# Recurrence gates as seven block products in place of eight, with the left projection moved ahead of the second gates

## The diff under test

For each tile the halves of Wa and Wi along k (10 blocks each) and the halves of u in k and in tokens form a 2 x 2 by 2 x 2 product, C11 and C12 being the two token halves of Wa's tile, C21 and C22 those of Wi's. The new form computes it with seven products M1 to M7 of 10 matmuls each (`rec_blk`). DVE builds three sums of weight blocks and one in place for each tile (`rec_s_ops`), four sums of u blocks once for each pass (`rec_t_ops`), and combines the products (`rec_quad_dve`); ACT copies M1 out of PSUM. In pass 1 the left projection and its GELU stand between the Wr projection and the gates, so the scan's result is multiplied by it tile by tile. The exponent of twice log a is taken on ACT and no longer by a square on DVE. The first column block of Wo comes through the ring, six of its token tiles run all of k but the last block ahead of the last scan, and the bias is added to x while Wo runs and not during the left projection. The load of x by token and the other blocks of Wo still start after the last scan.

```diff
+        e.wait_ge(S["pL"], KH)
+        e.dma_start(out=self.BOB, in_=self.d_bo[0:1, :].to_broadcast([128, D])).then_inc(S["BO"], 16)
         e.wait_ge(S["dSC"], 40)
...
+        xk = self.d_xk.rearrange("(t p) n -> p t n", p=128)
+        ys = YS[:].rearrange("p (t n) -> p t n", n=D)
         for c in range(4):
...
+            cs = slice(c * H2, (c + 1) * H2)
+            e.dma_start(out=ys[:, :, cs], in_=xk[:, :, cs]).then_inc(S["XK%d" % c], 16)
...
             rec += [("Wr%d" % ci, "pR", p * KH + ci + 1) for ci in range(KH)]
+            if p == 1:
+                rec += [("Wl%d" % ci, "pL", ci + 1) for ci in range(KH)]
             for ci in range(KH):
-                rec += [("Wa%d" % ci, "pA", p * 40 + 2 * ci + 1), ("Wi%d" % ci, "pA", p * 40 + 2 * ci + 2)]
-        rec += [("Wl%d" % ci, "pL", ci + 1) for ci in range(KH)]
+                rec += [("Wa%d" % ci, "rM2", p * KH + ci + 1), ("Wi%d" % ci, "rM4", p * KH + ci + 1)]
+        rec += [("Wo0_%d" % j, "pO", 8) for j in range(4)]
...
-        e.wait_ge(S["pA"], 80)
         e.wait_ge(S["dSC"], 40)
...
+        for c in (1, 2):
             for j in range(2):
                 o = O_U + (c % 2) * 10240 + j * 5120
                 e.dma_start(out=self.bg(o, 5120), in_=self.src("Wo%d_%d" % (c, j))).then_inc(S["WO%d" % (c % 2)], 16)
...
-            if ci < 4:
-                e.wait_ge(S["aRI"], 77 + ci)
-            else:
-                e.wait_ge(S["dLR"], ci - 3)
-            for k in range(KD):
-                mm = wr_mm(b, P[ci % 4], k)
-            mm.then_inc(S["pL"], 1)
-        HB = 20480
-        for u in range(32):
+                        e.wait_ge(S["aL"], ci - 3)
+                    for k in range(KD):
+                        mm = wr_mm(b, P[ci % 4], k)
+                    mm.then_inc(S["pL"], 1)
+            self.rec_quads_pe(e, rec_piece, p)
+        wo0 = [rec_piece() for _ in range(4)]
+
+        def wo_mm(u, k):
             c, t = divmod(u, 8)
             pb = P[(u % 6) // 2][:, (u % 2) * H2:(u % 2) * H2 + H2]
+            ho = 20480 + k * TW + t * 128
+            if c == 0:
+                w = RING[:, wo0[k // 5] + (k % 5) * H2:wo0[k // 5] + (k % 5 + 1) * H2]
+            else:
+                w = UH[:, (c % 2) * 10240 + k * H2:(c % 2) * 10240 + (k + 1) * H2]
+            return e.matmul(pb, UH[:, ho:ho + 128], w, start=(k == 0), stop=(k == KH - 1))
+
+        for u in range(6):
+            if u == 0:
+                e.wait_ge(S["aSG"], 4 * 39)
+            if u == 4:
+                e.wait_ge(S["aSG"], 4 * 39 + 1)
+                e.wait_ge(S["rU2"], 40)
+            for k in range(KH - 1):
+                if u == 0:
+                    e.wait_ge(S["dSC"], KH + k + 1)
+                wo_mm(u, k)
+        e.wait_ge(S["dSC"], 40)
+        for u in range(6):
+            wo_mm(u, KH - 1).then_inc(S["pO"], 1)
+        for u in range(6, 32):
+            c, t = divmod(u, 8)
             if t == 0:
-                e.wait_ge(S["WO%d" % (c % 2)], 32 * (c // 2 + 1))
-            if u == 0:
-                e.wait_ge(S["dLR"], 17)
-            if u >= 6:
-                e.wait_ge(S["dO"], u - 5)
+                e.wait_ge(S["WO%d" % (c % 2)], 64 if c == 3 else 32)
+            e.wait_ge(S["dO"], u - 5)
             for k in range(KH):
-                if u == 0 and k >= 17:
-                    e.wait_ge(S["dLR"], k + 1)
-                ho = HB + k * TW + t * 128
-                wo = (c % 2) * 10240 + k * H2
-                mm = e.matmul(pb, UH[:, ho:ho + 128], UH[:, wo:wo + H2], start=(k == 0), stop=(k == KH - 1))
+                mm = wo_mm(u, k)
             mm.then_inc(S["pO"], 1)
             if u >= 26:
...
+    def rec_blk(self, e, bank, w, x, stride):
+        for k in range(KQ):
+            mm = e.matmul(bank, w[:, k * 128:(k + 1) * 128], x[:, k * stride:k * stride + H2],
+                          start=(k == 0), stop=(k == KQ - 1))
+        return mm
+
+    def rec_m3(self, e, n):
+        S = self.S
+        e.wait_ge(S["rC22"], n + 1)
+        e.wait_ge(S["dRS"], 4 * n + 4)
+        self.rec_blk(e, self.quad_banks(n)[3], self.rec_sw(n, 2), self.UH[:, KQ * TW + H2:], TW).then_inc(S["rM3"], 1)
+
+    def rec_quads_pe(self, e, rec_piece, p):
+        S, UH, RING = self.S, self.UH, self.RING
+        b11, b21 = UH, UH[:, KQ * TW:]
+        for ci in range(KH):
+            n = p * KH + ci
+            a, b, c, d = self.quad_banks(n)
+            if ci == 0:
+                wa = rec_piece()
+                if p == 0:
+                    e.wait_ge(S["aR"], 18)
+                else:
+                    e.wait_ge(S["aL"], 18)
+                e.wait_ge(S["dU"], p * KH + KQ)
+                wa = RING[:, wa:wa + 2560]
+                self.rec_blk(e, a, wa, b11, TW).then_inc(S["rM1"], 1)
+                wi = rec_piece()
+                wi = RING[:, wi:wi + 2560]
+                w1 = rec_piece()
+                if p == 0:
+                    e.wait_ge(S["aR"], 20)
+                else:
+                    e.wait_ge(S["aL"], 20)
+                wa1 = RING[:, w1:w1 + 2560]
+                self.rec_blk(e, self.quad_banks(n + 1)[0], wa1, b11, TW).then_inc(S["rM1"], 1)
+                e.wait_ge(S["aRN"], n + 1)
+                for k in range(KQ):
+                    e.wait_ge(S["dU"], p * KH + KQ + 1 + k)
+                    mm = e.matmul(a, wa[:, 1280 + k * 128:1408 + k * 128], b21[:, k * TW:k * TW + H2],
+                                  start=(k == 0), stop=(k == KQ - 1))
+                mm.then_inc(S["rM2"], 1)
+            elif ci == 1:
+                wa = wa1
+                wi = rec_piece()
+                wi = RING[:, wi:wi + 2560]
+            else:
+                wa = rec_piece()
+                wa = RING[:, wa:wa + 2560]
+                e.wait_ge(S["aSG"], 4 * (n - 1))
+                self.rec_blk(e, a, wa, b11, TW).then_inc(S["rM1"], 1)
+                wi = rec_piece()
+                wi = RING[:, wi:wi + 2560]
+                e.wait_ge(S["rU2"], n - 1)
+            e.wait_ge(S["dRS"], 4 * n + 2)
+            if ci == 0:
+                e.wait_ge(S["dRT"], 40 * (p + 1))
+            self.rec_blk(e, b, self.rec_sw(n, 1), self.rec_t(p, 1), H2).then_inc(S["rM6"], 1)
+            if ci > 0:
+                self.rec_m3(e, n - 1)
+            e.wait_ge(S["dRS"], 4 * n + 3)
+            self.rec_blk(e, c, wi, self.rec_t(p, 2), H2).then_inc(S["rM7"], 1)
+            if ci > 0:
+                e.wait_ge(S["aRN"], n + 1)
+                self.rec_blk(e, a, wa[:, 1280:], b21, TW).then_inc(S["rM2"], 1)
+            if ci >= 2:
+                e.wait_ge(S["rC12"], n - 1)
+            self.rec_blk(e, d, self.rec_sw(n, 0), self.rec_t(p, 0), H2).then_inc(S["rM5"], 1)
+            e.wait_ge(S["rV"], n + 1)
+            self.rec_blk(e, c, wi[:, 1280:], self.rec_t(p, 3), H2).then_inc(S["rM4"], 1)
+        self.rec_m3(e, p * KH + KH - 1)
...
+            if p == 1:
+                for ci in range(KH):
+                    e.wait_ge(S["pL"], ci + 1)
+                    e.activation(UH[:, 20480 + ci * TW:20480 + (ci + 1) * TW], P[ci % 4][:], AF.Gelu_apprx_tanh,
+                                 bias=VEC[:, 20 + ci:21 + ci], scale=1.0).then_inc(S["aL"], 1)
+            for ci in range(KH + 1):
...
-            e.wait_ge(S["pL"], ci + 1)
-            e.activation(P[ci % 4][:], P[ci % 4][:], AF.Gelu_apprx_tanh,
-                         bias=VEC[:, 20 + ci:21 + ci], scale=1.0).then_inc(S["aL"], 1)
...
+    def rec_post_act(self, e, q):
+        S, YS, VEC = self.S, self.YS, self.VEC
+        a, _, c, _ = self.quad_banks(q)
+        A_, I_, E_ = self.rec_aie(q)
+        ci = q % KH
+        ba, bi = VEC[:, 40 + ci:41 + ci], VEC[:, 60 + ci:61 + ci]
+        if q >= 2:
+            e.wait_ge(S["dSC"], q - 1)
+        e.wait_ge(S["rC11"], q + 1)
+        e.activation(YS[:, A_:A_ + H2], a, AF.Sigmoid, bias=ba, scale=1.0).then_inc(S["aSG"], 1)
+        e.wait_ge(S["rC21"], q + 1)
+        e.activation(YS[:, I_:I_ + H2], c, AF.Sigmoid, bias=bi, scale=1.0).then_inc(S["aSG"], 1)
+        e.wait_ge(S["rC22"], q + 1)
+        e.activation(YS[:, I_ + H2:I_ + TW], self.rec_v(q), AF.Sigmoid, bias=bi, scale=1.0).then_inc(S["aSG"], 1)
+        e.wait_ge(S["rC12"], q + 1)
+        e.activation(YS[:, A_ + H2:A_ + TW], self.rec_u(q), AF.Sigmoid, bias=ba, scale=1.0).then_inc(S["aSG"], 1)
+        e.wait_ge(S["aSG"], 4 * q + 4)
+        e.activation(YS[:, E_:E_ + TW], YS[:, A_:A_ + TW], AF.Exp, scale=VEC[:, 236 + ci:237 + ci]).then_inc(S["aE0"], 1)
+        e.wait_ge(S["aE0"], q + 1)
+        e.activation(YS[:, A_:A_ + TW], YS[:, A_:A_ + TW], AF.Exp, scale=VEC[:, 216 + ci:217 + ci]).then_inc(S["aA"], 1)
+        e.wait_ge(S["dB2"], q + 1)
+        e.activation(YS[:, E_:E_ + TW], YS[:, E_:E_ + TW], AF.Ln, scale=-1.0).then_inc(S["aBE"], 1)
+        e.wait_ge(S["aBE"], 2 * q + 1)
+        e.activation(YS[:, E_:E_ + TW], YS[:, E_:E_ + TW], AF.Exp, scale=0.5).then_inc(S["aBE"], 1)
...
+                if p == 0 and ci == 18:
```

(227 more changed lines are left out.)

65 lines of the change are left out of this document (13 added, 52 removed).

## What the kernel has to compute

```python
def _rg_lru(u, Wa, ba, Wi, bi, lam):
    r = jax.nn.sigmoid(jnp.einsum('bsh,hk->bsk', u, Wa) + ba)
    i = jax.nn.sigmoid(jnp.einsum('bsh,hk->bsk', u, Wi) + bi)
    log_a = -C_RGLRU * jax.nn.softplus(-lam) * r
    a = jnp.exp(log_a)
    beta = jnp.sqrt(jnp.maximum(1.0 - jnp.exp(2.0 * log_a), 1e-12))
    drive = beta * (i * u)
    ...                                  # scan: h = a_t * h + d_t
left = jax.nn.gelu(jnp.einsum('bsd,dh->bsh', x, Wl) + bl)
r_in = jnp.einsum('bsd,dh->bsh', x, Wr) + br
conv = causal_depthwise_conv(r_in, conv_w, taps=4) + conv_b
right = _rg_lru(conv, Wa, ba, Wi, bi, lam)
attn = jnp.einsum('bsh,ho->bso', left * right, Wo) + bo
x1 = _layernorm(x + attn)
out = _layernorm(x1 + moe_ffn(x1))       # 8 experts and a shared one, inner size 1408
```

## Baseline

| what | value |
|---|---|
| time, median of 3 runs | 3673.86 us (3670.89 to 3728.04) |
| the profiled execution, its own time | 3674.43 us |
| span of its slowest core (4) | 3672.9 us |
| spans of all cores | 3661.3 to 3672.9 us |
| granted TensorE clock | 0.996 to 0.997 |
| busy: PE, DVE, ACT | 3592.4 (98%), 1994.8 (54%), 677.7 us (18%) |
| gate matmuls (L423): weight loads, busy, idle before | 3200, 687.6 us, 3.4 us |
| Wr and Wl matmuls (L380): weight loads, idle before | 1920, 30.0 us |
| longest wait inside the left projection (L380 on L914) | 4.6 us |
| gates run, first to last matmul start | 166.2 to 994.8 us |
| last scan of pass 1 (L907) starts | 1004.7 us |
| Wo matmuls (L451), first to last start | 1139.4 to 1282.3 us |

### One profiled run, no edit

One profiled execution on the slowest core, in us unless ns is written; L12 is line 12 of the kernel. 1 busy time (PEld: TensorE's weight loads), 2 busy tenths in 40 slices (PEclk: granted clock), 3 DMA queues, 4 the chain that ended last, 5 costly groups with the idle time before them and its releaser, 6 DMA issues.

```text
span 3672.9 us, 45541 instructions; the slowest of 8 cores (3661.3 to 3672.9 us)
## 1 busy us (share of the span) xinstructions
PE 3592.4 (98%) x16680; PEld 1570.4 (43%) x17016; DVE 1994.8 (54%) x2808; ACT 677.7 (18%) x775; POOL 312.3 (9%) x589
## 2 busy tenths in 40 slices
PE   7999999999999999999999999999999999999998
PEld 3444444444444444444444444444444444444443
DVE  3534345334433475566656656566566565665655
ACT  2344443444410211010100100101001010010011
POOL 1000000000000000010111010110110011000100
PEclk9999999999999999999999999999999999999999
DMA  7555444444478154654565455545644556445543
GB/s 122 94 90 97 79 70 81 79 73 78 75 167 133 32 115 71 106 83 76 99 123 91 84 120 93 112 90 100 126 83 80 122 100 126 81 89 121 94 78 123
DMA packets 103607, 354.17 MB, mean 96 GB/s; under 512 B 11616, under 2 KB 12896, under 8 KB 100192
## 3 DMA queue, kind: packets, MB, share of 16 engines
q0 software_dynamic: 82448, 296.39, 46.6%
q1 hardware_dynamic: 20944, 54.85, 5.1%
HBM read 633.92 MB, written 13.63 MB: 176 GB/s over the span
## 4 chain that ended last, share of the span: by engine, by line
PE 94%; DMA 3%; issue 1%; DVE 1%; ACT 0%; SPq 0%; POOL 0%; DVEq 0%; ACTq 0%; POOLq 0%
PE P L492 36%; PE P L616 20%; PE P L423 19%; PE P L380 9%; PE P L451 4%; PE P L715 2%; DMA BIG<-bo 1%; PE P L702 1%; PE P L632 1%; DMA BIG<-xt 1%; PE P L592 1%; PE P L573 1%; DMA BIG<-wstream 1%; PE P L624 1%; PE P L475 0%
## 5 line engine op out<-in xcount | busy, mean ns | idle before, releaser
L492 PE MATMUL P<-BIG 128*128 128x512 bf16 x6030 | 1355.6, 379 | 16.4 <-DVE BIG L1012 3.3
L492 PEld LDWEIGHTS P<-BIG 128*128 128x128 bf16 x6160 | 587.2, 98 | 737.8 <-issue 56.2
L616 PE MATMUL P<-BIG 128*128 128x512 bf16 x3437 | 786.5, 379 | 5.2 <-issue 0.8
L423 PE MATMUL P<-BIG 128*128 128x512 bf16 x3136 | 687.6, 379 | 3.4
L616 PEld LDWEIGHTS P<-BIG 128*128 128x128 bf16 x3520 | 338.4, 98 | 416.8 <-issue 18.7
L423 PEld LDWEIGHTS P<-BIG 128*128 128x128 bf16 x3200 | 313.1, 98 | 377.5
L380 PE MATMUL P<-BIG 128*128 128x512 bf16 x1882 | 419.3, 383 | 30.0 <-DMA BIG<-wstream 18.5
L323 POOL DMA_DIRECT2D BIG<-wstream x340 | 180.8, 539 | 2168.7 <-PE P L577 1014.7
L1102 DVE SCALAR_TENSOR_TENSOR YS<-P,STT,YS 128x512 f32<-128x512 f32 x256 | 180.3, 746 | 255.8 <-PE P L632 255.6
L380 PEld LDWEIGHTS P<-BIG 128*128 128x128 bf16 x1920 | 188.8, 99 | 259.6 <-issue 37.3
L894 DVE TENSOR_TENSOR YS<-YS 128x1024 f32<-128x1024 f32 x40 | 49.0, 1226 | 370.0 <-ACT YS L775 370.0
(11 more groups left out here) (141 smaller groups left out, 2371.6 us busy)
## 6 DMA issues: line engine op xcount, KB each, us to landing
BIG<-wstream POOLq DMA_DIRECT2D x368, 512.0 KB, 6.9
BIG<-wstream POOLq DMA_DIRECT2D x80, 640.0 KB, 6.8
BIG<-x1t SPq DMA_DIRECT2D x56, 512.0 KB, 22.1
BIG<-wstream POOLq DMA_DIRECT2D x40, 384.0 KB, 9.2
BIG<-wstream POOLq DMA_DIRECT2D x8, 1280.0 KB, 19.1
BIG<-xt POOLq DMA_DIRECT2D x8, 1024.0 KB, 15.2
YS<-xtok SPq DMA_DIRECT2D x8, 1024.0 KB, 26.8
out<-YS SPq DMA_DIRECT2D x8, 1024.0 KB, 4.9
```

Source lines behind the costliest of these rows:

```text
L423: mm = e.matmul(pb[:, h * H2:(h + 1) * H2], RING[:, b + k * 128:b + k * 128 + 128], UH[:, k * TW + h * H2:k * TW + (h + 1) * H2], start=(k ...
L492: mm = e.matmul(bank, w[:, k * 128:(k + 1) * 128], x[:, k * stride:k * stride + H2], start=(start and k == 0), stop=(stop and k == 7))
L616: mm = e.matmul(pb, self.bg(O_GH + k * TW + t * 128, 128), self.fslot(n)[:, (k - DK[j][0]) * H2:(k - DK[j][0] + 1) * H2], start=(k == 0), ...
```

## On the chip

The kernel now needs 0.92% less time.

The changed kernel takes 3638.6 us (median of four runs, 3638.2 to 3744.1) beside 3673.5 us before: a ratio of 0.9908, 95% interval 0.9892 to 0.9924. That is 35 us less, inside the stated range and about half of the forecast gain of 68 us. In some executions one half of the chip runs at a lower clock and the time is longer, so the lowest times of each kernel are compared, and cores of the other half.

A forecast was written before the change was run, and what follows sets the result against it. The prediction took TensorE to bound the kernel in both gate passes, over 99% busy. Its terms, -86 + 8 + 5 + 3 + 10 - 8 = -68 us, gave 3606 us, range 3582 to 3645.

The forecast's parts named there:

- within 2%: Whole kernel: the case of a time within 2% of the kernel before, chance 0.58, against 0.38 faster and 0.04 slower.
- The matmuls removed: Gates, both passes: 400 of 3,200 matmuls go at an unchanged pace, all on the path, worth 86.2 us.
- DVE setting the pace of the gates in pass 1: Gates of pass 1: DVE takes about 15.6 us a tile, TensorE 15.1, so about 8 us are lost.
- The start of the gates in pass 0: Start of pass 0: gates wait for the last convolution, weight sums and u sums, about 5 us lost.
- The end of each pass: End of both gate passes: M3 waits for the last combination, 1.6 us each, 3 in the sum.
- Wo waiting for x: Output projection: x's first quarter needs some 13 us, then bias adds, with 9 us of work left; some 10 us idle.
- The old idle times gone: Old gates and left projection: idle 3.4 us and a 4.6 us wait disappear, 8 us gained.
- The rival that would have made the kernel slower: Gates: DVE, waiting on ACT's chain, needs 18 us a tile, 116 us over, about 3712 us; slower by over 2%: 0.04.

## Afterwards

### Why the prediction was half right

The main cause of the measured outcome: 400 of 3,200 matmuls went from stretches in which TensorE never stopped, 86 us, and 52 us were given back in two places, 36 of them in the output projection waiting for x by token and 16 at the start of the gates in pass 0. Putting 400 matmuls back into the changed kernel raised its time by 83 to 87 us, and its slowest span from 3637.2 to 3723.5; leaving the load of x out took the time from 3638 to 3601 us; leaving it out and mending the start of pass 0 gave 3594 us, 44 us less.

The time, 3638.6 us, lies in the range of 3582 to 3645, and "within 2%" was the likelier case. The sum behind it was -68 us and the measurement -35, so the steps are judged one by one. That the range held was partly luck: without the 8 us for DVE, which did not come, the forecast would have been 3598 us and the same range around it 3574 to 3637, below the measured time.

1. **The matmuls removed, 86.2 us: right.** The pace of 464 in 100 us is the same before and after, and the 400 matmuls put back confirm the price. The feed-forward part starts 35.6 us ahead and ends 35.7 us ahead, so nothing was won or lost behind the attention part.
2. **DVE setting the pace of the gates in pass 1, 8 us: wrong, it costs nothing.** The forecast added up recorded durations and 0.1 us for each dependence and came to 15.6 us for a tile (beside TensorE's 15.1 that is 0.5 us a tile or 10 in all, not the 8 that went into the sum). Durations of neighbours overlap: adds recorded at 0.69 us start 0.61 us apart. DVE needs about 14.5 of the 15.11 us and waits 0.64 us for TensorE in a tile. It was close, with DVE 92% busy from 900 to 1000 us.
3. **The start of the gates in pass 0, forecast 5 us: mis-sized, it is 16.2 us** (64 matmuls from 165 to 195 us where 139 fit). The forecast looked at what remains after the last tile and not at the loop that leads there. In the changed kernel the small copy of head columns, which the next tile's convolution needs, stands behind the sums of u blocks on DVE, ACT waits 5.46 us for it, and DVE then waits 1.56 us for ACT: 7.7 us for a tile where TensorE takes 6.9. Over nine tiles the lag grows to 7 us, and the four weight sums come on top. TensorE is idle for 11.5 us in pieces, and the rest of the loss is clock: it was granted 0.77 on average, against 1.00 in the same window before. With the copy moved ahead of the sums the loop took 6.9 us, 101 matmuls ran in that window, and the kernel took 3629.1 to 3631.5 us, 8 us less.
4. **The end of each pass, 1.6 us each: right, 1.7 each** in TensorE's waits for DVE's last combination.
5. **Wo waiting for x, forecast 10 us: the term that failed most, it is 36.4 us** (39 matmuls from 1090 to 1135 us where 208 fit). The mechanism was named, since the load is asked for when the last scan is done and too little of Wo is left to cover it; but the landing was sized as two transfers of the old kind, 13 us, and took 36.0 us for the first quarter and 49 us for the second. The rest of that step was close: the eight bias adds took 4.9 us, and TensorE had 11 us of work left where 9 were forecast. The old transfers were rows of 8 KB; the new quarters are slices of 2 KB. While the Wo blocks load, both queues move nearly the same number of packets (164 and 166 in 10 us), so x gets 0.34 MB and Wo 1.54 MB. The page "DMA: Bandwidth & Descriptors" of the Trainium skill, section "Queues, rings and completion order", says that each DMA engine goes round the queues that have work, a packet at a time; by that rule, and if the packets that the profile counts are the page's, the equal counts are what one would see, and the trace agrees. With the Wo blocks held back until the first quarter was there, it landed in 11.1 us, TensorE's wait fell from 33.5 to 13.5 us and the kernel took 3621.9 us. With rows of 8 KB the first tile landed in 6.8 us, but the kernel's lowest time was still 3629.1 us, because the first column block then needs all eight tiles, and they came over 63.5 us. So the shape of the packets is not the whole of it; the start of the load behind the last scan is the other part, and no run here started it earlier.
6. **The old idle times gone, 8 us: half right.** The wait of 4.6 us inside the old left projection is gone, and it had cost 6.2 us: from 1050 to 1070 us the kernel before ran 64 matmuls where 93 fit, at a clock of 0.91. The 3.4 us of the old gates were never lost. The profile has only 3,136 of their 3,200 matmul records, and most likely shows idle time where records are missing; the weight loads are complete, 3,840 from 166.0 to 994.6 us, and at 0.2155 us each they fill 827.5 of those 828.6 us.

The two windows of the kernel before (busy time and count of PE, PEld, DVE, ACT and POOL, then the granted clock):

```profile
166.00:994.60 828.60, 824.54 (x3764) 375.65 (x3840) 347.15 (x302) 365.76 (x317) 55.85 (x104) 1.00 0.47 81
1050.00:1070.00 20.00, 15.30 (x64) 6.55 (x64) 9.43 (x12) 2.18 (x2) 1.06 (x2) 0.91 0.60 130
```

The sum with the measured terms: -86.2 + 16.2 + 3.4 + 36.4 - 6.2 = -36.4 us, beside -35.7 by the spans. Its part ahead of the output projection, -72.8 us, is what the first Wo matmuls show, 72.9 us ahead. Two of the misses, 26 and 11 us, pull one way, and the DVE term of 8 us the other.

The clock belongs to both stops. Of the 45 us from 1090 to 1135 only 33.5 are waits; in the 20 us from 1100 to 1120, without a matmul, the granted clock was 0.50, which is 1.2 GHz of 2.4, and the first matmuls behind the wait still ran at it (15 matmuls in the 5 us from 1125 to 1130, at 0.56, where 23 fit). "TensorE: Matmul & The Clock Gate", part 1, section "What's actually happening", of the Trainium skill says that an idle array is set to half rate and returns to the full one after work; the trace agrees, with its 0.50 in the wait and 1.00 from 1130 on.

The rival that would have made the kernel slower, DVE taking 18 us for a tile behind ACT's chain, did not come: DVE's waits for ACT were 0.24 us in a tile, as ACT's sigmoids and exponentials run beside DVE's adds and weight sums. Its time was also added up wrongly: 3674 + 116 - 68 is 3722 us and not 3712.

### What to carry to other kernels

Work taken from a TensorE that never stopped was paid in full here, 83 to 87 us for 400 matmuls; the care of a forecast belongs on the seams, where stages that used to cover a load or another engine's tail are moved or shortened. For each load ask what will cover it in the new order and which queue it then shares, and take its speed from packets of its own size, since two queues moved packets in equal numbers, and 2 KB packets beside ones of 9 KB on average got a fifth of the bytes. On an engine close to its limit, use the spacing of starts, not the sum of recorded durations. Count matmuls by their weight loads before an idle time of a few us is booked as a loss. And when two engines work on a tile in turns, add the round trip: a copy of 0.16 us at the wrong place made the loop 0.8 us longer for each tile.

### What the runs showed of the hardware

- The issue of a load in small packets took long: four transfers of 2 MB in 2 KB packets took 0.4 to 27 us each to issue beside the Wo loads and 0.4 to 9.8 us with the Wo loads held back, against 0.3 to 2.0 us for eight of 1 MB in rows of 8 KB. That the issue waits for its queue to be served fits this but was not tested.
- Alone, the same 2 KB packets were not slow: 3.37 MB in 10 us (1130 to 1140), against 0.34 MB beside the other queue.
- DVE at 92% of the time, with bf16 sums in SBUF at each tile, did not hold back TensorE's pace (464 in 100 us), and the weight transfers of 640 KB landed in 7.3 us by the median of the whole run (6.8 before).
